# Moving slots in the state-space loop of a decoder kernel: sums two steps behind the scan

### What is the reference?

```python
for i in range(nl):                      # 4 layers; x is (4, 512, 256)
    h = _rms(x, norm_w[i])
    xz = jnp.einsum('bld,ed->ble', h, W_in[i])
    xi, z = jnp.split(xz, 2, axis=-1)    # 512 channels each
    xp = jnp.pad(xi, ((0, 0), (dc - 1, 0), (0, 0)))
    xc = conv_b[i] + sum((xp[:, k:k + L, :] * conv_w[i][:, k] for k in range(dc)))
    xc = _silu(xc)
    dbc = jnp.einsum('bld,ed->ble', xc, W_x[i])
    delta, Bm, Cm = jnp.split(dbc, [rk, rk + n], axis=-1)
    delta = jax.nn.softplus(jnp.einsum('blr,dr->bld', delta, W_dt[i]) + b_dt[i])
    A = -jnp.exp(A_log[i])               # 512 channels x 16 states
    deltaA = jnp.exp(delta[..., None] * A)
    BX = (delta * xc)[..., None] * Bm[:, :, None, :]
    _, hs = jax.lax.associative_scan(combine, (deltaA, BX), axis=1)
    y = jnp.einsum('bldn,bln->bld', hs, Cm) + D[i] * xc
    out = jnp.einsum('bld,ed->ble', y * _silu(z), W_out[i])
    x = x + out
```

### Which lines change?

Five things are moved, and no arithmetic is changed. The sum over the states of step W is issued two turns after its step (was one), and the two matmuls of the direct term, which were the first part of the sum of steps 0 and 1, are a function of their own in the same turns as before. The squares for the norm move from slot 22 to 11 on ScalarE and the reciprocal behind them from 23 to 13 on VectorE. The chain of the softplus for the second half of the channels begins one slot later on ScalarE, with its parts on VectorE and GpSimd. The four projections of the gate go from slots 19 to 22 to slots 20, 21, 23 and 24 on TensorE, and their evictions on ScalarE to the slots behind those.

```diff
+Z_SLOT = (20, 21, 23, 24)
...
-                if w in (20, 23):
-                    series(j, w // 23)
+                if w in (20, 24):
+                    series(j, w // 24)
...
-                if w in (22, 26):
-                    delta(j, w // 26)
+                if w in (22, 27):
+                    delta(j, w // 27)
...
-                if w == 22:
+                if w == 11:
                     norm_sum(j)
...
-                    if w == 19 + 2 * hf:
+                    if w == 19 + 3 * hf:
...
-                    if w == 16 + 2 * hf:
+                    if w == 16 + 3 * hf:
...
-                    if w == 17 + 2 * hf:
+                    if w == 17 + 3 * hf:
...
-                    if w == 18 + 2 * hf:
+                    if w == 18 + 3 * hf:
...
-                if 20 <= w < 24:
-                    c = w - 20
+                if w - 1 in Z_SLOT:
+                    c = Z_SLOT.index(w - 1)
...
-                if 19 <= w < 23:
-                    bank = free(i, f"z{w - 19}")
-                    project_in(CI + w - 19, bank).then_inc(sh_ps, 1)
+                if w in Z_SLOT:
+                    c = Z_SLOT.index(w)
+                    bank = free(i, f"z{c}")
+                    project_in(CI + c, bank).then_inc(sh_ps, 1)
...
+            def direct(i, hf):
+                pe.wait_ge(d_dd, i // B + 1)
+                if i:
+                    pe.wait_ge(d_yz, 4 * i - 2 + 2 * hf)
+                for c in (2 * hf, 2 * hf + 1):
+                    pe.matmul(PS[:, c, :], dgd[:, c, :], m_xc[:, c, :], start=True, stop=False)
+
             def add_up(W):
                 i, w = W // N_STEP, W % N_STEP
                 n, hf = w // 2, w % 2
-                if n == 0:
-                    pe.wait_ge(d_dd, i // B + 1)
-                    if i:
-                        pe.wait_ge(d_yz, 4 * i - 2 + 2 * hf)
-                    for c in (2 * hf, 2 * hf + 1):
-                        pe.matmul(PS[:, c, :], dgd[:, c, :], m_xc[:, c, :], start=True, stop=False)
                 pe.wait_ge(d_hc, W + 1)
...
-                    if W:
-                        add_up(W - 1)
+                    if W >= 2:
+                        add_up(W - 2)
+                    if 1 <= w < 3:
+                        direct(i, w - 1)
...
-                    if i + 1 < N_ITEM and w in (17, 19):
-                        capped(i + 1, w // 2 - 8)
-                    if w == 23 and i + 2 < N_ITEM:
+                    if i + 1 < N_ITEM and w in (17, 20):
+                        capped(i + 1, w // 20)
+                    if w == 13 and i + 2 < N_ITEM:
                         inverse(i + 2)
```

More of the change, by code:

```diff
@@ L973, in _ @@
             ln(0, 2)
-            for w in range(22, N_STEP):
+            for w in range(11, N_STEP):
                 opening(-2, w)
@@ L1340, in _ @@
                         opening(i, w)
-            add_up(N_STEP * N_ITEM - 1)
+            for W in range(N_STEP * N_ITEM - 2, N_STEP * N_ITEM):
+                add_up(W)
             for w in O_SLOT:
```

### What does the profiler show before the change?

One profiled execution on the slowest core, in us unless ns is written; L12 is line 12 of the kernel. 1 busy time (PEld: TensorE's weight loads), 2 busy tenths in 40 slices (PEclk: granted clock), 3 DMA queues, 4 the chain that ended last, 5 costly groups with the idle time before them and its releaser, 6 DMA issues.

```text
span 4846.5 us, 47769 instructions
## 1 busy us (share of the span) xinstructions
PE 3999.0 (83%) x14984; PEld 2038.4 (42%) x14992; DVE 3135.2 (65%) x4273; ACT 2329.8 (48%) x4232; POOL 2281.4 (47%) x1206
## 2 busy tenths in 40 slices
PE   7888888888869995888888888888888966676766
PEld 3433443444449992233333333333333323333333
DVE  3555446446541112699999998999899995554454
ACT  4444445435422223666666666666666542232332
POOL 2344334324410004678777787778777773120210
PEclk9999999999979997899999999999999998887988
DMA  6000000000058882011111111111111120000000
GB/s 208 18 5 10 18 13 2 18 14 9 1 197 316 310 321 86 22 36 33 45 34 37 31 45 33 38 33 45 33 38 33 33 65 33 1 13 13 0 5 4
DMA packets 102370, 272.71 MB, mean 56 GB/s; under 512 B 9776, under 2 KB 55728, under 8 KB 96400
## 3 DMA queue, kind: packets, MB, share of 16 engines
q1 hardware_dynamic: 97216, 256.75, 15.6%
q0 software_dynamic: 4944, 13.51, 0.8%
HBM read 237.32 MB, written 32.90 MB: 56 GB/s over the span
## 4 chain that ended last, share of the span: by engine, by line
PE 54%; DVE 15%; POOL 15%; issue 11%; ACT 3%; SPq 1%; DMA 1%; DVEq 0%; POOLq 0%; ACTq 0%
POOL AR L706 10%; PE PS L1319 6%; PE PS L1112 6%; PE PS L1095 6%; PE PS L1083 6%; PE PS L1208 6%; PE PS L1059 5%; DVE AR L1760 5%; PE PS L1067 4%; PE PS L1264 4%; PE PS L1218 3%; DVE PS L1754 3%; PE PS L1235 2%; POOL AR L664 1%; ACT AR L769 1%
## 5 line engine op out<-in xcount | busy, mean ns | idle before, releaser
L706 POOL TENSOR_TENSOR AR<-AR 128x1024 f32<-128x1024 f32 x512 | 1212.7, 2370 | 520.5 <-DVE AR L1760 520.4
L605 POOL TENSOR_TENSOR AR<-AR,rden 128x1024 f32<-128x1024 f32 x320 | 605.7, 1893 | 1292.0 <-DVE rden L1523 1225.8
L1319 PE MATMUL PS<-AR,ident 128*128 128x512 f32 x2048 | 1034.4, 629 | 195.7 <-POOL AR L706 195.6
L1760 DVE TENSOR_TENSOR_SCAN AR<-AR,PS 128x1024 f32<-128x1024 f32 x512 | 1170.3, 2286 | 17.6
L968 ACT ACTIVATE AR<-AR,mcol 128x511 f32<-128x511 f32 x1024 | 664.9, 711 | 143.1 <-DVE AR L1760 139.5
L1754 DVE TENSOR_TENSOR PS<-AR,PS 128x1024 f32<-128x1024 f32 x512 | 627.9, 1226 | 143.3 <-PE PS L1305 127.7
L1319 PEld LDWEIGHTS PS<-AR,ident 128*128 128x128 f32 x2048 | 367.6, 194 | 680.3 <-issue 341.4
L1095 PE MATMUL PS<-ident,AR 128*128 128x128 f32 x2560 | 345.2, 278 | 124.4 <-issue 67.1
L1095 PEld LDWEIGHTS PS<-ident,AR 128*128 128x128 f32 x2560 | 276.8, 142 | 383.7 <-issue 363.5
L1083 PE MATMUL PS<-AR 64*128 64x512 f32 x1280 | 365.0, 651 | 52.0 <-ACT AR L769 23.0
L769 ACT ACTIVATE AR<-PS,nm 128x512 f32<-128x512 f32 x384 | 260.1, 683 | 282.2 <-DVE nm L1503 217.0
(11 more groups left out here) (265 smaller groups left out, 4798.3 us busy)
## 6 DMA issues: line engine op xcount, KB each, us to landing
AR<-in_xw SPq DMA_DIRECT2D x39, 3072.0 KB, 10.4
AR<-mid_cs SPq DMA_DIRECT2D x256, 256.0 KB, 3.3
mid_xs<-AR SPq DMA_DIRECT2D x32, 512.0 KB, 8.0
AR<-mid_xs SPq DMA_DIRECT2D x39, 128.0 KB, 9.5
mid_ys<-AR POOLq DMA_DIRECT2D x39, 128.0 KB, 8.0
AR<-in_ctx SPq DMA_DIRECT2D x8, 512.0 KB, 5.1
AR<-in_mask SPq DMA_DIRECT2D x4, 1024.0 KB, 5.2
mid_x<-AR SPq DMA_DIRECT2D x8, 512.0 KB, 3.0
```

The source lines that it names most:

```text
L605: pool.tensor_tensor(probs[:, i % 4], probs[:, i % 4], rden[:, i % 4, :].rearrange("p (q o) -> p q o", o=1).to_broadcast([P, 2, 512]), ALU ...
L706: pool.tensor_tensor(m_HC[:, W % 3], m_H[:, W % 3, :].rearrange("p (c s) -> p c s", c=2), m_cb[:, n % 4:n % 4 + 1, :].to_broadcast([P, 2, ...
L1319: ins = pe.matmul(PS[:, 2 * hf + c, :], ident[:], m_HC[:, W % 3, c, :], start=False, stop=n == NS - 1)
L1760: v.tensor_tensor_scan(m_H[:, W % 3, :], m_dA[:, W % 4].rearrange("p c s -> p (c s)"), PS[:, 4:6, :].rearrange("p c s -> p (c s)"), 0.0, A ...
```

### What were the times without the change?

| What | Before |
|---|---|
| time of the profiled execution | 4848.16 us |
| its span | 4846.5 us |
| busy share of the span: PE / DVE / ACT / POOL | 83% / 65% / 48% / 47% |
| scan L1760 (DVE), count and mean | 512 x 2286 ns |
| multiplication by B L1754 (DVE), count and mean | 512 x 1226 ns |
| multiplication by C L706 (POOL), count and mean | 512 x 2370 ns |

### What was predicted before the run?

VectorE was taken to set the pace, 3512 ns a step. Gains of 4.5 us (spread), 2 (root) and 1 (cap) make 7.5 us an item, over 14 to 15 items some 107 us: 4740 us, range 4695 to 4790.

### Faster or slower?

New time over old: 0.9782, so faster.

The changed kernel takes 4740.16 us (median of 4 runs, 4737.63 to 4745.97) against 4846.52 us, a ratio of 0.9782 with a 95% interval of 0.9765 to 0.9799: 106 us less.

The account below looks back on a forecast made before the run.

Parts of the forecast that it names:

- the wait for the spread: VectorE waiting for the spread of B before its multiplication: 7.1 us an item, of which 4.5 us counted as won.
- The sums behind GpSimd: In-order TensorE stands at the sum behind GpSimd, 147.0 us of waits; sums two turns behind let it reach its projections.
- The root: VectorE's wait for the root of the norm: earlier squares take it off VectorE's way, about 2.0 us an item.
- GpSimd falling behind: Slots 20 to 31: GpSimd has some 47 us of work against VectorE's 43; the gating of slot 0 waits about 2 us.
- The convolutions and direct terms: TensorE's work on these leaves it about 1 us late in slots 2 to 8, relief not won.
- The cap: The second cap's later slot on VectorE saves 1 to 1.5 us an item; 1 us counted.
- The way to slower: Slot 11 squares and table loads delay ScalarE's decays, item ends wait 2 us more: 4880 us; slower by over 0.2%: 0.05.

### Why was the prediction right?

**The main cause.** In the loop over the items VectorE sets the pace, with 3.51 us of multiplication and scan a step, and the change made 106 us by removing waits of VectorE; 23.1 us of these stand in the trace as busy time of the caps, the VectorE instruction, two an item, that limits a term of the softplus. Two parts of the change carry it about equally. With the sums over the states moved two turns behind the scan and nothing else, the kernel took 4800.5 us, 44 us less; with the whole change but the sums one turn behind, 4783.5 us, 43 us more than the 4740.2 us of the whole. With the second half of the softplus chain and the gate projections moved alone it took 4802.2 us, 42 us less. Both shorten the idle time before VectorE's multiplication, 124.7 us in the loop before: to 70.2 us with the sums alone, to 90.1 us with the chain and the projections alone, and to 48.1 us in the whole change. The early squares of the norm gave 6 us alone, and 16 us on top of the two others. The three parts alone add up to 93 us; some 13 us more come only when they are made together.

**The total, 4740 us, was right, and its split into VectorE's waits nearly so; its split by moves was not.** The prediction counted 7.5 us an item: 4.5 net from the wait for the spread (B, which TensorE spreads over the partitions ahead of the multiplication), 2 from the wait for the root of the norm on ScalarE, 1 from the caps. In the traces, over 15 items, all idle time before the multiplication fell by 76.6 us, and a new wait of the gating (the finished sums times the silu of the gate) took 24.4 us back: 52.2 us net, 3.5 an item. The root gave 27.5 us over the 14 items that have one, 2.0 an item, and the caps 23.1 us, 1.5 an item. The spread was sized one microsecond an item too high and the cap half of one too low. The 4.5 is also more than the prediction's own terms leave, since 7.1 less the 2 and the 1 that it took off are 4.1. By moves it gave the lag of the sums 4.5 us an item, some 68 us, where 43 to 44 were measured, and the early squares 30 us, where 6 to 16 were. That the errors cancel to within a microsecond is luck: the changed kernel's own four runs lie 8 us apart.

**The sums behind GpSimd: right.** The prediction said that TensorE, which works in order, reached the spread late because it stood at the sum until GpSimd's product was there. With the sums alone two turns behind, TensorE's waits for GpSimd in the loop fell from 195.6 to 4.3 us and VectorE's for the spread from 127.7 to 69.3 us (18.6 us of both lie ahead of the first scan); the wait of 3.02 us that VectorE had before at slot 30 of an item (2605.84 us) is not there any more in that item.

**The gate projections: not priced, and that was wrong.** The prediction's sum put all the relief of the spread on the lag. But at slot 22 TensorE waited for something else: it had reached the second gate projection and needed PSUM bank 7, which ScalarE, in the middle of the softplus chain, had not yet emptied. Before the change, TensorE's own timeline there (start, length, idle time before), and these waits in the whole loop (total us, times, longest):

```profile
2693.11 1.88 PE L1319 MATMUL PS<-AR,ident 128*128 128x512 f32 x4
2698.55 2.87 PE L1235 MATMUL PS<-AR 128*128 128x512 f32 x4 [3.56 <-ACT AR L946]
2701.35 0.60 PE L1305 MATMUL PS<-AR,sel 64*128 64x512 bf16 x1
...
PE PS L1235 <- ACT AR L946: 48.4, 15, 3.6
```

The spread follows that projection in order, starts at 2701.35 us, and VectorE waits 1.57 us for it. The lag alone does not help here: with only the sums moved, TensorE's waits for ScalarE's copies out of this bank are 59.5 us instead of 48.4 us. With the chain and the projections moved alone they are 10.4 us, and VectorE's idle time before its multiplication fell from 124.7 to 90.1 us. Which of the moves in that part does it, the later chain (with its cap) or the wider slots, was not run apart and stays open.

**The root: the wait was right, its worth only in part.** The prediction took the 2 us an item that VectorE waited for ScalarE's root as won altogether. The wait did vanish, but other waits grew in its place, as if it had been a pause in which GpSimd and TensorE caught up. Moved alone, the early squares removed 27.5 us of waiting and 20.5 us came back before the multiplication; with the squares put back into the whole change, the root's wait was 34.0 us and the kernel only 16 us slower, 4756.7 us.

**GpSimd falling behind: right.** The prediction said that in slots 20 to 31 GpSimd has some 47 us of work against VectorE's 43, and that the gating of slot 0 would wait 2 us for it. In the trace after GpSimd works from 2666.52 to 2712.84 us, 46.3 us, on twenty such operations without a gap, and the gating waits 24.4 us more in all, 1.6 us an item. Without two multiplications of the softplus chain in each item on GpSimd (4.7 us) that wait fell from 26.5 to 5.6 us and the kernel to 4711.2 us. The gating itself waits for TensorE, but GpSimd begins it: at 2692.08 us in the trace after, the sum waits 2.09 us for GpSimd's product and then takes 3.03 us, where other sums take 1.88 to 1.98 us.

```profile
2692.08 3.03 PE L1322 MATMUL PS<-AR,ident 128*128 128x512 f32 x4 [2.09 <-POOL AR L707]
...
2694.90 2.57 PE L1236 MATMUL PS<-AR 128*128 128x512 f32 x4
```

**The convolutions and direct terms: right.** TensorE's work on them was said to leave the spread about 1 us an item late in slots 2 to 8. In the trace after, those waits in the item that slot 4 at 2601.03 us belongs to are 0.57, 0.25 and 0.25 us, 1.1 us together.

**The cap: right, with no reason given; the traces show one.** The prediction expected 1 to 1.5 us an item from the later slot of the second cap and did not say why. Before, the second cap stood behind a residual addition, and in 11 of 15 items GpSimd had begun its product 0.15 or 0.16 us before the cap, which then took 2.75 to 2.77 us; after, it stands directly behind the scan, starts first and takes 0.67 us. Of the kernel before, the residual, GpSimd's product and the cap:

```profile
2690.30 0.40 DVE L1776 TENSOR_TENSOR AR<-PS,AR 128x256 f32<-128x256 f32 x1
...
2690.45 2.37 POOL L706 TENSOR_TENSOR AR<-AR 128x1024 f32<-128x1024 f32 x1 [1.21 <-DVE AR L1760]
...
2690.61 2.77 DVE L1743 TENSOR_SCALAR AR<-AR 128x1024 f32<-128x1024 f32 x1
```

The cap ended 0.56 us behind the product. After, the cap begins 0.16 us ahead of it:

```profile
2663.68 0.67 DVE L1749 TENSOR_SCALAR AR<-AR 128x1024 f32<-128x1024 f32 x1
2663.84 2.72 POOL L707 TENSOR_TENSOR AR<-AR 128x1024 f32<-128x1024 f32 x1 [1.41 <-DVE AR L1766]
```

There GpSimd's product takes 2.72 us instead of 2.37. The Trainium skill, "SBUF — State Buffer", section "Who interferes with whom", says that VectorE in a two-port mode, which it says a tensor_scalar can enter, and GpSimd exclude each other for a whole instruction, and that whichever issues first has the ports. The trace agrees: 2.77 us for the cap behind GpSimd, 0.67 us ahead of it. With the sums alone moved the cap kept its old slot and the 30 caps of the loop took 45.2 us; with the chain and the gate projections alone moved, 20.0 us.

**The way to slower did not come.** The prediction's way to 4880 us was that ScalarE's squares and table loads at slot 11 make the decays late, and that each item ends waiting 2 us more for the delayed sums. The decays were not late: VectorE's idle time before the scan is 17.6 us before and after. Nor did the delay of the sums by itself hold up the end of an item: with the sums alone moved the gating waited 3.2 us in all, as before.

### What carries over to other kernels?

When an engine that works in order serves both a loop's next step and its last one, put the work that waits for a slow partner a turn later than the work that others wait for, and look at every other wait that the same engine meets before it: here the sum and an eviction of a shared bank each held the same spread. A wait on the pace-setting engine is worth its length only if no partner uses the pause to catch up; take off what comes back elsewhere, which a run with that wait alone removed shows. Where an operation on VectorE behaves as the cap did here, place it so that it starts just ahead of a GpSimd instruction, not just behind one.

### What did the runs show of the hardware?

What a cap (tensor_scalar, 128x1024 fp32, SBUF to SBUF) costs on VectorE depended on which engine started first. Of the 30 in the loop before the change, 11 started 0.15 or 0.16 us behind a GpSimd product of 128x1024 and took 2.75 to 2.77 us, and 16 started 0.16 or 0.17 us ahead of one and took 0.67 us. With the early squares alone, one that started 1.18 us behind a product took 1.73 us: it too ended 0.55 us behind the product. The scan beside those products stayed at 2285 to 2290 ns in all runs.

TensorE's granted clock dropped after two of the waits told above, for GpSimd's product at the sum: 2.20 us before the change and 2.09 us after it. The stretches from each of these sums on, before and after (us, busy time and count of each engine, granted clock as the third number from the end):

```profile
2600.00:2605.40 5.40, 5.31 (x8) 2.03 (x8) 2.80 (x2) 0.67 (x2) 5.40 (x4) 0.68 0.15 49
...
2692.00:2697.40 5.40, 5.32 (x8) 2.03 (x8) 4.68 (x3) 1.33 (x2) 5.40 (x4) 0.68 0.21 49
```

A clock of 0.68 is a mean of the two levels: inside the first stretch it was 0.50 (1.2 GHz) from 2601 to 2603 us and 1.00 (2.4 GHz) from 2604 us on, and the stretches on either side of both had 1.00. A group of four matmuls (x4) that takes 1.88 to 1.98 us at 1.00 took 2.20 to 3.40 us there, so these two waits cost TensorE more than their own length. Not every such wait does: before the change, a sum that had waited 2.20 us for GpSimd at 2471.77 us took 1.98 us, with the clock at 1.00 from there to 2477 us.
